# One GNN attention layer on 8 cores: Wk loaded as one transfer instead of four

### Which function is being tuned?

```python
q = x @ Wq.T + bq                       # x 4096x512, Wq 512x512
k = key @ Wk.T + bk
v = value @ Wv.T + bv
scores = jnp.einsum('nd,md->nm', q, k) / 4096 ** 0.5
adj_scores = scores * adj
adj_scores = jnp.where(jnp.abs(adj_scores) < 1e-05, -1e9, adj_scores)
prob = jax.nn.softmax(adj_scores, axis=-1)
h = jnp.einsum('nm,md->nd', prob, v) @ Wm.T + bm
return layernorm(x + h)
```

### What does the change do?

Wk is laid out by partition on the host: each of the 128 partitions gets its four rows of 512 floats side by side, 8 KB in all, and the whole matrix is loaded by one transfer of 1 MB on one semaphore. Before, four transfers of 256 KB brought it, in rows of 2 KB, each on a semaphore of its own. The tile in the core's memory holds the same values in the same places. ScalarE's four operations on Wk now all wait for the one semaphore.

```diff
-        wk_in = [sem(f"wk_in{c}") for c in range(C)]
+        wk_in = sem("wk_in")
...
-            for c in range(C):
-                sp.dma_start(wk_s[:, c], Wk[c * P:(c + 1) * P]).then_inc(wk_in[c], 16)
+            sp.dma_start(wk_s[:], Wk).then_inc(wk_in, 16)
...
             def round_wk(o):
-                act.wait_ge(wk_in[o], 16)
+                act.wait_ge(wk_in, 16)
                 act.activation(wk_h[:, o], wk_s[:, o], ACT.Copy).then_inc(wk_hi, 1)
...
-        "Wk": np.ascontiguousarray(L0_gnn_Wk),
+        "Wk": np.ascontiguousarray(np.asarray(L0_gnn_Wk).reshape(C, P, D).transpose(1, 0, 2)),
```

### What did one profiled run look like?

How to read it: one execution, slowest core, us unless ns; L and a number is a source line. 1 busy time by engine, 2 the same in 40 slices (tenths; PEclk the granted TensorE clock), 3 DMA queues, 4 the chain that set the end, 5 groups by cost and what they waited for, 6 DMA issues and landing times.

```text
span 229.1 us, 2552 instructions; the slowest of 8 cores (227.7 to 229.1 us)
## 1 busy us (share of the span) xinstructions
PE 223.8 (98%) x996; PEld 186.3 (81%) x996; DVE 193.2 (84%) x209; ACT 118.6 (52%) x134; POOL 20.4 (9%) x16
## 2 busy tenths in 40 slices
PE   8999999999999999999999999999999999999992
PEld 8788888888888888888888888888888888888881
DVE  1879989797099999998899999999999999843763
ACT  2358797553157765763324865655555566310522
POOL 0002300000000000000004006600000000005022
PEclk9999999999999999999999999999999999999999
DMA  6899993003999685573602943414160000000013
GB/s 170 252 323 345 330 265 162 4 0 140 280 326 315 246 345 182 184 237 132 183 0 32 289 109 122 142 41 121 67 183 0 0 3 0 0 0 0 3 46 137
DMA packets 10141, 32.74 MB, mean 143 GB/s; under 512 B 785, under 2 KB 913, under 8 KB 8082
## 3 DMA queue, kind: packets, MB, share of 16 engines
q1 hardware_dynamic: 10130, 32.58, 44.5%
HBM read 31.53 MB, written 1.05 MB: 142 GB/s over the span
## 4 chain that ended last, share of the span: by engine, by line
PE 94%; DMA 2%; DVE 1%; issue 1%; ACT 1%; POOL 0%; POOLq 0%; ACTq 0%
PE bank L254 30%; PE bank L253 30%; PE bank L255 30%; DMA xw_s<-xw_in 2%; PE bank L274 1%; PE bank L278 1%; PE bank L282 1%; PE bank L342 0%; PE bank L339 0%; PE bank L346 0%; DVE y L740 0%; DVE stats L748 0%; ACT xt_h L401 0%; POOLq L85 0%; POOL rs L513 0%
## 5 line engine op out<-in xcount | busy, mean ns | idle before, releaser
L253 PE MATMUL bank<-qp_h,hi 128*128 128x512 f32 x128 | 49.8, 389 | 0.0
L254 PE MATMUL bank<-qp_l,hi 128*128 128x512 f32 x128 | 49.8, 389 | 0.0
L255 PE MATMUL bank<-qp_h,lo 128*128 128x512 f32 x128 | 49.8, 389 | 0.0
L253 PE MATMUL bank<-p_h,hi 128*128 128x512 f32 x124 | 48.2, 389 | 0.0
L254 PE MATMUL bank<-p_l,hi 128*128 128x512 f32 x124 | 48.2, 389 | 0.0
L255 PE MATMUL bank<-p_h,lo 128*128 128x512 f32 x124 | 48.2, 389 | 0.0
L526 DVE TENSOR_TENSOR lo<-raw,hi 128x1024 fp32r<-128x1024 f32 x34 | 42.1, 1244 | 0.1
L383 ACT ACTIVATE hi<-raw 128x1024 fp32r<-128x1024 f32 x34 | 35.4, 1046 | 7.9 <-DMA raw<-keyT_in 7.9
L454 ACT ACTIVATE p_h<-t_s 128x1024 fp32r<-128x1024 f32 (+1 forms) x17 | 17.2, 1010 | 32.7 <-PE bank L255 32.6
L438 ACT ACTIVATE mag<-t_s 128x1024 f32<-128x1024 f32 (+1 forms) x17 | 17.2, 1012 | 32.3 <-DVE t_s L595 32.3
L595 DVE TENSOR_TENSOR t_s<-bank,adj_s 128x1024 f32<-128x1024 f32 (+1 forms) x17 | 19.8, 1163 | 10.7 <-DMA adj_s<-adj_in 7.1
(11 more groups left out here) (100 smaller groups left out, 250.9 us busy)
## 6 DMA issues: line engine op xcount, KB each, us to landing
raw<-keyT_in SPq DMA_DIRECT2D x8, 1024.0 KB, 11.5
adj_s<-adj_in SPq DMA_DIRECT2D x8, 1024.0 KB, 8.7
raw<-value_in SPq DMA_DIRECT2D x8, 1024.0 KB, 6.6
xw_s<-xw_in SPq DMA_DIRECT2D x4, 512.0 KB, 7.0
wk_s<-Wk_in SPq DMA_DIRECT2D x4, 256.0 KB, 10.9
raw<-WmT_in SPq DMA_DIRECT2D x1, 1024.0 KB, 18.4
raw<-Wv_in SPq DMA_DIRECT2D x1, 1024.0 KB, 7.3
y<-x_in SPq DMA_DIRECT2D x1, 1024.0 KB, 6.8
```

Of the source, the lines that this page charges most:

```text
L253: pe.matmul(dst, ah, bh, start=start, stop=False, skip_group_check=True)
L254: pe.matmul(dst, ah, bl, start=False, stop=False, skip_group_check=True)
L255: return pe.matmul(dst, al, bh, start=False, stop=stop, skip_group_check=True)
```

### How long did it take before?

| | us |
|---|---|
| median of 3 runs | 230.62 (230.62 to 230.83) |
| the profiled execution | 230.87 |
| its span, slowest core (core 2) | 229.1 |
| spans of the 8 cores | 227.7 to 229.1 |
| TensorE busy (matmuls) | 223.8 (98%) |
| VectorE busy | 193.2 (84%) |
| ScalarE busy | 118.6 (52%) |
| DMA | 32.74 MB, mean 143 GB/s |

### What was predicted before the run?

TensorE was taken to bound the kernel without slack; core 2 would lose about 1.1 us and the time rise a bit less: 230.6 + 0.8 = 231.4 us, between 230.5 and 232.2 us.

### What happened to the run time?

Change in run time: +0.51%.

The changed kernel took 232.22 us (median of 4 executions, 231.66 to 232.45); the kernel before, beside it, 230.73 us (230.62 to 231.5). The ratio is 1.0051, with a 95% interval of 1.003 to 1.0071: slower by about 1.2 us by the ratio and by 1.5 us by the medians. Ratios, and averages over executions further down, leave out the few executions in which some cores had a granted clock of 0.83 to 0.88 and which took 255 to 263 us; the medians of the experiments include them.

What follows compares the result with a forecast made beforehand.

Steps and rivals of the forecast that it cites:

- TensorE has no slack, so a stall at the start is paid in full at the end: Whole span: TensorE's only listed wait is 0.8 us at the very start, so any opening hold-up is added to the end.
- Pieces 0 and 1 are lost as an early start, and ScalarE waits for the last byte: Opening, load of Wk: ScalarE started on the first piece at 14.34 us; after, everything waits for the last byte.
- 2.8 us from the last byte to the first matmul on Wk: Opening: ScalarE's high part 0.65 us, VectorE's two low parts 1.37 us, low part of q 0.7 us, plus small gaps.
- The last byte at 15.9 us on core 2, from 16.3 us less 0.4 us for longer rows: Landing of Wk: last byte at about 16.3 us, less perhaps 0.4 us for longer rows (an estimate), so 15.9 us.
- Keys issued 2 us sooner help nobody: SyncE's loads behind Wk: key blocks are issued 2 us sooner without gain, since TensorE waits for no key block.
- The time goes up by 0.8 us, a bit less than the 1.1 us that core 2 loses; the other cores lose 0.3 to 0.8 us: First matmul on Wk, core 2: 17.59 to about 18.7 us; whole time up 0.8 us, as core 2 was slowest.
- The rival, that the one transfer is so much better that it is whole by 14.8 us on core 2, and nothing stalls: Load of Wk, 8 KB rows: time stays at 230.6 us, or 230.3 us; chance of within 0.2% was 0.32.

Runs made afterwards that it cites:

- the other four: Ratios to the kernel before: new layout of Wk with four transfers 1.0008; two transfers 1.0003; four in reverse order 1.0059; changed kernel with later loads held back 1.0034.

### Why was the prediction right, and what it sized too small?

The main cause of the outcome: with one transfer ScalarE can begin on Wk only when its last byte has landed, at 14.9 us in the mean of the eight cores, where with four transfers it began on the first piece at 12.8 us. About 1.3 us of these 2.1 us were slack (from ScalarE's start to TensorE's first matmul on Wk the work needs 2.8 us, and had 4.1 us before); the rest holds up TensorE, whose first matmul on Wk moved from 16.9 to 17.7 us in the mean and on the slowest core came 0.95 us after it was due. With the four transfers kept and only issued in reverse order, so that the first piece wanted lands last, the kernel took 232.17 us, against 232.22 us for the change and 230.7 to 230.8 us for the kernel before. With two transfers, the half that is wanted first ahead, it took 230.98 us.

- **TensorE has no slack, so a stall at the start is paid in full at the end.** Right. From the first matmul on Wk to the end of the span it was 211.5 us before and 211.6 us after.
- **Pieces 0 and 1 are lost as an early start, and ScalarE waits for the last byte.** Right: its first operation on Wk starts at 15.50 us on core 7, where the transfer landed at 15.47 us. The Trainium skill, page "DMA: Bandwidth & Descriptors", section "Why a DMA increments its semaphore by 16 and not by 1", says that only the full count of 16 means that all the data is there, and that a lower count doesn't tell which bytes are. The trace agrees in that this kernel, which waits for the full count, began on no part of Wk sooner.
- **2.8 us from the last byte to the first matmul on Wk.** Right: on core 7 it was 18.26 less 15.50 us, which is 2.8 us, and within 0.1 us of that on the others.
- **The last byte at 15.9 us on core 2, from 16.3 us less 0.4 us for longer rows.** Off, for two reasons. The last of the four pieces landed at 15.1 us in the mean of the eight cores before, and the single transfer at 14.9 us, so the longer rows and the saved issues gave 0.2 us at most, and perhaps nothing: with four transfers of 2 KB rows of which ScalarE needed the last one first, it could start at 15.0 us in the mean. And 16.3 us was the latest core of one execution, while after, core 2 had Wk at 14.7 us. The same skill page, in "Rules for kernel authors", advises 1 MiB or more per DMA for bandwidth and joining small transfers. The traces show at most 0.2 us of that for the last byte, far less than the 2.1 us by which the first usable byte comes later.
- **Keys issued 2 us sooner help nobody.** Right, and they hardly hurt: with the later loads held back behind the one transfer it still took 231.85 us, ratio 1.0034 against 1.0051, with intervals that overlap. A few tenths of a microsecond from them can't be excluded.
- **The time goes up by 0.8 us, a bit less than the 1.1 us that core 2 loses; the other cores lose 0.3 to 0.8 us.** This is the term that was mis-sized: measured 1.2 us by the ratio and 1.5 us by the medians, so that the 232.22 us lie at the very edge of the range (232.2). Core by core, TensorE's first matmul on Wk came 0 to 1.5 us after it was due, and core 2's span stayed at 229.1 us. The profiled executions alone differ by 0.8 us in both span and time, but they are one draw of each. Over its four executions the changed kernel's slowest core had 229.9, 230.3, 230.6 and 230.5 us, against 229.1 us in the profiled execution before. I took it that the slowest core of before would be the slowest after. In fact another core is, and which one changes from run to run. The spans of all executions show two parts. The mean over the cores rose by 0.9 us, from 228.5 us (31 executions of the kernel before) to 229.4 us (4 of the changed kernel). The slowest core was on average 0.6 us above that mean before and 0.9 us after; with the four transfers in reverse order it was 1.0 us above, with two transfers 0.6 us. The late use of Wk thus costs the cores 0.9 us on average and spreads them further apart. A likely reason, argued and not tested by itself: before, a late landing of Wk was mostly covered by slack (core 2 had its first piece only at 14.3 us and lost nothing), and after, a late landing goes through to the end, and the slowest of eight cores takes the worst one. It landed between 14.2 and 15.5 us in the profiled execution of after.
- **The rival, that the one transfer is so much better that it is whole by 14.8 us on core 2, and nothing stalls.** On core 2 it was even whole at 14.7 us, but TensorE still waited there for 1.3 us, since in that execution the pieces of `xw` had landed about 1 us sooner and the last matmul of q started at 15.77 us, where it was 17.36 us before. A bound taken from one core's q holds only with that core's landings.

### What carries over to other kernels?

Before joining transfers, look at what the consumer does with the first piece: where it starts on that piece right as it lands, joining moves its start to the last byte, and only the slack behind it pays for that. Here two transfers, cut so that the half wanted first comes first, cost nothing that can be told from zero (230.98 us, ratio 1.0003, interval 0.9984 to 1.0022), while one cost over a microsecond. And in a kernel whose first stage is fed by loads, size such a stall for the unluckiest core of several executions, not for the slowest core of one profile.

### What did the runs show that I had not expected?

Three waits more on ScalarE, each met long before, made the kernel 1.0 us slower (231.86 us, ratio 1.0043), nearly all of it behind the last store's issue. The time from issue to landing of that last store shows where it goes. On core 0, first in the kernel before, then with three more waits:

```profile
DMA to landing us min/median/max: 2.0/2.0/2.0
```

```profile
DMA to landing us min/median/max: 2.9/2.9/2.9
```

The page of the profile lists the instruction queues of the slowest core; in the kernel with three more waits:

```profile
q8 instruction: 8, 0.13, 0.3%
q14 instruction: 4, 0.03, 0.1%
```

The kernels before and after have 3 packets on queue 14 on their pages. I first took this for one instruction fetch more. It is not: the page ends with the span, and the kernel before has its fourth packet behind it. On core 0 with three more waits, between 227 and 228 us, while the last store (issued at 226.29 us) is under way:

```profile
q14 instruction: 1, 0.01, 4.7%
```

On core 0 of the kernel before, between 229 and 230 us, about 1 us behind the end of its span at 228.7 us:

```profile
q14 instruction: 1, 0.01, 2.0%
```

This holds without exception. With three more waits, and in the kernel in which ScalarE waited for all four transfers, the fourth packet comes 0.8 to 1.6 us after the last store's issue on all eight cores, and that store lands 2.5 to 3.3 us after its issue. In the kernel before, the changed kernel and the other four, it comes behind the span's end on all eight cores, and the store lands within 2.0 to 2.1 us. The kernel in which ScalarE waited for all four transfers has no wait more in total, it only moves three of them up to the first operation on Wk; yet its page and that of the three more waits both count 2554 instructions, and that of the kernel before 2552.

The Trainium skill, page "Runtime: NRT & Kernel Launch", section "Instruction fetch mechanics", says that an engine fetches its instructions in blocks over a DMA queue of its own while it executes the ones it has, and that crossing a block's boundary is mostly hidden. These runs fit a fetch that came early enough to run beside the last store and was not hidden; that it is this fetch which holds up the store's last bytes is argued from their falling together, and no run moved the fetch alone. Whoever adds, moves or takes away a few instructions in an experiment should compare the tail behind the last matmul before reading the time: here the tail was as large as the effect in question.
